# Turning the attention maxima as float32 instead of float16

### What does this kernel compute?

```python
# x: (8, 512, 128); 16 heads of 64; causal attention and a feed-forward part on the same normalised input
xn = _layernorm(x, axis=-1)
q, k, v = (jnp.einsum('ntc,hdc->nhtd', xn, w) for w in (w_q, w_k, w_v))
a = jnp.einsum('nhtd,nhsd->nhts', q, k) / sqrt(64)
a = jnp.where(causal, -jnp.inf, a)          # causal: t < s
a = jax.nn.softmax(a, axis=3)
y = jnp.einsum('nhts,nhsd->nthd', a, v).reshape(8, 512, -1) @ w_o
s = xn @ Win + bin_
h = relu(s[..., None] * W1 + b1)            # 64 x 16 inner values per token
f = ((h * W2).sum(-1) + b2) @ Wout + bout
return x + y + f
```

### What does the change do?

The tile `mx` grows from 8 to 128 columns a pair, the last 120 set to zero once by GpSimd at the start. The float16 tile `mx16`, its semaphore and the VectorE instruction that wrote it are gone, with VectorE's wait for its own last maximum. TensorE waits for the maxima themselves and turns the 128x128 float32 tile with the float32 identity into float32 PSUM; it turned a 128x8 float16 tile before. `max_rows` reads 8 rows of that PSUM and applies the scale and offset while it writes float16 `mrow`; before it was a plain copy of float16. The two thresholds on `consts` go up by one for the new memset.

```diff
@@ -40,6 +40,7 @@
     LIFT = 8.0 * float(np.log(64.0))
     BIG = -1.0e30
     LOWEST = -3.0e38
+    MAXES = CH
     HALF = T // 2
 
 
@@ -201,8 +202,7 @@
         VW = D + 1
         v_hi = sb("v_hi", [P, QUADS, TT, 4, VW], f16)
         v_lo = sb("v_lo", [P, QUADS, TT, 4, D], f16)
-        mx = sb("mx", [P, 2, 2 * TT], f32)
-        mx16 = sb("mx16", [P, 2, 2 * TT], f16)
+        mx = sb("mx", [P, 2, P], f32)
         mrow = sb("mrow", [2 * TT, 2, P], f16)
         p32 = sb("p32", [P, 2, CH * 512], f32)
         p_hi = sb("p_hi", [P, 2, CH * 512], f16)
@@ -224,7 +224,7 @@
 
 
         def turned_to(p):
-            return approx_bank[(CH * p + CH - 1) % 2][0:2 * TT, 0:P // 2].bitcast(f16)
+            return approx_bank[(CH * p + CH - 1) % 2][:, 0:P]
 
         x_in = [sem(f"x_in{n}") for n in range(NB)]
         w_in_qk = sem("w_in_qk")
@@ -244,7 +244,6 @@
         mrow_in = [sem(f"mrow_in{s}") for s in range(SB)]
         approx_done = sem("approx_done")
         max_done = sem("max_done")
-        mx16_done = sem("mx16_done")
         turned = sem("turned")
         mrow_done = sem("mrow_done")
         score_done = sem("score_done")
@@ -387,7 +386,8 @@
 
             pool.memset(v_hi[:, :, :, :, D:VW], 1.0).then_inc(consts, 1)
             pool.memset(wout[:, :, :], 0.0).then_inc(consts, 1)
-            pool.wait_ge(consts, 12)
+            pool.memset(mx[:, :, 2 * TT:P], 0.0).then_inc(consts, 1)
+            pool.wait_ge(consts, 13)
             pool.memset(stack[D:D + 1, :, K_MX, :, :], MSC).then_inc(consts, 1)
 
 
@@ -629,10 +629,6 @@
                                                   mx[:, b, h * TT + i:h * TT + i + 1])
                     at += w
                 last.then_inc(max_done, 1)
-                if c == CH - 1:
-                    dve.wait_ge(max_done, CH * g + CH)
-
-                    V.tensor_scalar(mx16[:, b, :], mx[:, b, :], -1 / MSC, LIFT / MSC, ALU.mult, ALU.add).then_inc(mx16_done, 1)
 
 
             def max_rows(n, p):
@@ -640,7 +636,7 @@
                 dve.wait_ge(turned, g + 1)
                 if positive(g - 1):
                     dve.wait_ge(mrow_in[(p - 2) % SB], 16 * uses(n, p - 2))
-                V.tensor_copy(mrow[:, p % 2, :], turned_to(p)).then_inc(mrow_done, 1)
+                V.tensor_scalar(mrow[:, p % 2, :], turned_to(p)[0:2 * TT, :], -1 / MSC, LIFT / MSC, ALU.mult, ALU.add).then_inc(mrow_done, 1)
 
             def p_low(g, p, c):
                 s = slice(c * 512, (c + 1) * 512)
@@ -794,8 +790,10 @@
                 last.then_inc(approx_done, 1)
 
             def turn_maxima(g, p):
-                pe.wait_ge(mx16_done, g + 1)
-                nc.tensor.transpose(turned_to(p), mx16[:, p % 2, :], id16[:, :]).then_inc(turned, 1)
+                if g == 0:
+                    pe.wait_ge(consts, 14)
+                pe.wait_ge(max_done, MAXES * (g + 1))
+                nc.tensor.transpose(turned_to(p), mx[:, p % 2, :], id32[:, :]).then_inc(turned, 1)
 
             def scores(n, p, c):
 
@@ -854,7 +852,7 @@
                         pe.wait_ge(w_lo_done, 5)
                     job(0, True, *j, x_read=1 if j[:2] == ("Q", 0) else None)
                     if j[:2] == ("V", 1):
-                        pe.wait_ge(consts, 13)
+                        pe.wait_ge(consts, 14)
                         for c in range(2):
                             scores(0, 0, c)
                     if j[:2] in APPROX_MADE:
```

### What does the profiler show before the change?

How to read it: one execution, slowest core, us unless ns; L and a number is a source line. 1 busy time by engine, 2 the same in 40 slices (tenths; PEclk the granted TensorE clock), 3 DMA queues, 4 the chain that set the end, 5 groups by cost and what they waited for, 6 DMA issues and landing times.

```text
span 662.1 us, 21333 instructions
## 1 busy us (share of the span) xinstructions
PE 605.4 (91%) x7312; PEld 418.3 (63%) x7312; DVE 592.7 (90%) x1885; ACT 550.0 (83%) x1043; POOL 458.5 (69%) x521
## 2 busy tenths in 40 slices
PE   2458999999999999999999999999999999999684
PEld 1125676677757776677767776677766676667552
DVE  5887999999989999999999999899999999899832
ACT  3238998889989898889988899789988899789771
POOL 3005697758876697658876598668877598667882
PEclk9679999999999999999999999999999999999998
DMA  9442443244324343344334343434344244433200
GB/s 257 99 95 51 97 98 79 68 98 114 77 71 97 83 113 77 87 96 102 77 83 98 82 102 77 98 81 98 81 98 95 67 101 94 97 73 92 49 1 17
DMA packets 67596, 58.28 MB, mean 88 GB/s; under 512 B 8608, under 2 KB 67104, under 8 KB 67488
## 3 DMA queue, kind: packets, MB, share of 16 engines
q1 hardware_dynamic: 67488, 56.91, 35.9%
HBM read 4.32 MB, written 2.10 MB: 10 GB/s over the span
## 4 chain that ended last, share of the span: by engine, by line
PE 46%; DVE 38%; issue 7%; SPq 3%; POOL 3%; ACT 1%; DMA 0%; DVEq 0%; POOLq 0%; ACTq 0%
PE job L725 15%; PE score L725 12%; DVE approx L628 12%; PE y L725 9%; PE approx L725 5%; DVE qk L598 4%; DVE y L655 4%; DVE mx L628 3%; DVE mx L635 3%; DVE yT L601 3%; DVE p_lo L648 3%; DVE v_lo L594 3%; PE job L760 3%; POOL p_lo L398 1%; SPq L294 1%
## 5 line engine op out<-in xcount | busy, mean ns | idle before, releaser
L398 POOL TENSOR_TENSOR p_lo<-p,p_hi 128x512 f16<-128x512 f32 x256 | 309.2, 1213 | 139.3 <-ACT p_hi L483 139.3
L628 DVE CUSTOM_DVE_ANT_0 approx<-approx,maskb 128x512 f32<-128x512 f32 (+3 forms) x512 | 242.7, 506 | 24.3 <-PE approx L725 22.6
L476 ACT ACTIVATE p<-score 128x512 f32<-128x512 f32 x320 | 192.5, 602 | 56.2 <-PE score L725 50.2
L725 PE MATMUL score<-stack 128*128 128x512 f16 (+7 forms) x1024 | 222.0, 301 | 0.5 <-ACT p L476 0.4
L483 ACT ACTIVATE p_hi<-p 128x512 f16<-128x512 f32 x320 | 204.1, 638 | 1.7
L725 PE MATMUL y<-v_hi,p_hi 128*128 128x65 f16 x1280 | 149.4, 194 | 6.7 <-POOL p_lo L398 4.9
L725 PE MATMUL y<-v_lo,p_hi 128*128 128x64 f16 x1280 | 149.6, 194 | 0.0
L725 PE MATMUL y<-v_hi,p_lo 128*128 128x65 f16 x1280 | 149.5, 193 | 0.0
L725 PEld LDWEIGHTS y<-v_hi,p_hi 128*128 128x128 f16 x1280 | 120.0, 97 | 26.3 <-POOL p_lo L398 6.5
L725 PE MATMUL approx<-stack 128*128 128x512 f16 (+3 forms) x512 | 123.1, 303 | 9.5 <-DMA stack<-qk 6.0
L725 PEld LDWEIGHTS y<-v_lo,p_hi 128*128 128x128 f16 x1280 | 118.5, 98 | 8.0
(11 more groups left out here) (78 smaller groups left out, 959.4 us busy)
## 6 DMA issues: line engine op xcount, KB each, us to landing
stack<-qk SPq DMA_DIRECT2D x384, 128.0 KB, 2.4
xs<-x_dram SPq DMA_DIRECT2D x8, 256.0 KB, 5.6
out_dram<-res SPq DMA_DIRECT2D x8, 256.0 KB, 2.7
stack<-mrow SPq DMA_DIRECT2D x64, 2.0 KB
w_raw<-wqT_dram SPq DMA_DIRECT2D x1, 512.0 KB, 3.8
w_raw<-wkT_dram SPq DMA_DIRECT2D x1, 512.0 KB, 6.0
w_raw<-wvT_dram SPq DMA_DIRECT2D x1, 512.0 KB, 7.0
w_raw<-wo_dram SPq DMA_DIRECT2D x1, 512.0 KB, 8.3
```

The lines of the kernel that those rows point to most:

```text
L398: pool.tensor_tensor(p_lo[:, p % 2, s], p32[:, p % 2, s], p_hi[:, p % 2, s], ALU.subtract).then_inc(p_lo_pool, 1)
L476: nc.scalar.activation(p32[:, p % 2, c * 512:(c + 1) * 512], score_bank[(CH * p + c) % 2][:, :], ACT.Exp, scale=SCALE).then_inc(exp_done, 1)
L628: last = V.tensor_tensor_reduce(src[:, at:at + w], src[:, at:at + w], maskb[:, T - w:T], 1.0, LOWEST, ALU.add, ALU.max, mx[:, b, h * TT + ...
L725: return nc.tensor.matmul(o, l, r, start=start, stop=stop)
```

### What were the times without the change?

| | us | share of the span |
|---|---|---|
| median of the timed runs | 663.2 | |
| profiled execution, its own time | 663.93 | |
| span of its core | 662.1 | |
| PE (TensorE) busy | 605.4 | 91% |
| PE busy in 200 to 350 us and in 350 to 500 us | 147.46 and 147.49 of 150 | 98% |
| DVE (VectorE) busy | 592.7 | 90% |
| ACT (ScalarE) busy | 550.0 | 83% |
| POOL (GpSimd) busy | 458.5 | 69% |
| DVE L635, conversion of the maxima, 64 times | 34.6, mean 540 ns | |
| DVE L643, copy to `mrow`, 64 times | 13.2, mean 206 ns | |
| chain that ended last: PE, DVE, issue | | 46%, 38%, 7% |
| of that chain: DVE mx L635; DVE mx L628 | | 3%; 3% |

### What did the forecast say?

It took TensorE (46%) and VectorE (38% of the chain that ended last) to share the limit. Some 23 us, half taken back, left 11; plus 3 at the ends, less 3 for turn and copy: 652 us, 8 in 10 between 643 and 660.

### Did it help?

Change in run time: -2.5%.

The changed kernel took 647.0 us (median of 4 runs, 646.0 to 648.1) against 663.6 us for the kernel before: a ratio of 0.9749, interval 0.9724 to 0.9773. That is 16.6 us less; the forecast was 11 us less, 652 us, with a range of 643 to 660 us.

What follows compares the result with a forecast made beforehand.

Steps and rivals of the forecast that it cites:

- That it gets faster, because VectorE leads part of the time and the conversion stands in that part: VectorE's conversion of the maxima, 3% of the chain that ended last, about 20 us, goes; faster was given 0.88.
- That TensorE takes half of the gain back: TensorE's own work, 98% busy between 200 and 500 us, takes back half of some 23 us, leaving 11 us.
- the gap of the own wait: VectorE's wait for its own last maximum before the conversion: about 0.1 us on the chain at half of 64 pairs.
- 3 us more come at the start and the end: At the start and end of the kernel, 3 us more gained, on top of the 11 us.
- the float32 turn and the scaled copy cost 3 us: TensorE's turn costs 0.03 to 0.06 us more a pair, the scaled copy out of PSUM under 0.05 us; 3 us together.
- The strongest way to slower: Vanished waits return in full TensorE; a float32 turn costing 0.25 us takes 16 us against 12 gained: 667 us; slower 0.05.

### Why the forecast had the right sign and was too small

**The main cause.** The gain is the time that VectorE's small float32 to float16 conversion was held up by GpSimd. The conversion read and wrote SBUF. When it came while GpSimd was running the subtraction of the low part, or the feed-forward part's addition, it did not end until that had ended: 8 columns took up to 0.97 us, 0.54 us on average, 34.6 us for all 64 pairs. With the conversion kept in the changed kernel and waited for by the turn, the kernel took 664.7 us, as slow as before the change. With only its source exchanged for 8 columns of PSUM, every conversion took 0.17 us, 10.6 us in all, and the kernel took 646.8 us, the same as the changed kernel's 647.0 us. From SBUF, too, the conversions that nothing held took 0.17 us, so PSUM is not the faster source by itself. The 24 us of holding between these two runs are worth 17.9 us of time.

The Trainium skill (SBUF — State Buffer, section "SBUF: two separate sides") says that VectorE and GpSimd take a shared pair of ports by an exclusive lock, held for the whole instruction, when VectorE runs in a two-port mode, or has two SBUF inputs while GpSimd's instruction reads SBUF. The trace agrees with such a lock: a held conversion ended 0.02 to 0.03 us after GpSimd's instruction, and there was no holding once the source was PSUM. The conversion has one SBUF input, so it would have to be the two-port case; no trace here shows in which mode it ran.

**That it gets faster, because VectorE leads part of the time and the conversion stands in that part: right.** VectorE was 38% of the chain that ended last and is 3%. The wait of TensorE ahead of the turn went from 14.5 to 3.7 us. The forecast took the conversion's length from the trace, though, and did not ask why 8 columns should take 0.17 us at one pair and 0.97 us at another; the holding by GpSimd was not in it.

**That TensorE takes half of the gain back: wrong in size.** The forecast took 23 us off the chain (20 us of conversion, about 3 us of gap) and gave half back, because TensorE was 98% busy; this is the step that failed. The distance from the matmul ahead of the turn to the one behind it, summed over the 64 turns, fell from 53.1 to 30.4 us. That is 22.7 us, about what the forecast took off; the span fell by 17.5 us, so some 5 us came back elsewhere, and not 11 us. TensorE was not as full as 98% says. For the same 7312 matmuls the page gives 605.4 us busy before and 596.4 us after, so this sum is not the time that they need. Between 200 and 350 us TensorE was busy for 147.46 us of 150 before and for 149.82 us after, 1.6% more, while a sequence of 8 pairs became 3.3% shorter (75.19 to 72.71 us). Its slack is better read from the distance between turns: at the pairs with a conversion of 0.96 us this fell from 9.93 to 9.34 us, at one with 0.17 us only from 8.91 to 8.71 us.

**That the gap of the own wait is part of it: not seen.** With the wait put back alone the kernel took 648.5 us (645.8 to 649.8), which is not apart from 647.0 us. The conversion's plain 0.17 us with its wait cost nothing measurable either, as the run with the PSUM source shows (646.8 us).

**That 3 us more come at the start and the end: wrong.** The addition of the first sequence's residual on VectorE, which comes after 13 of the 64 turns, starts 2.4 us earlier (154.14 to 151.79 us), no more than the 2.5 us that 8 pairs gain further on. The stretch from the seventh to the eighth such addition is 0.2 us shorter (53.24 to 53.01 us). The gain lies between, 15.0 us over six sequences.

**That the float32 turn and the scaled copy cost 3 us: wrong.** With the conversion put back and waited for, which leaves just these two apart from the kernel before, the ratio was 0.9997 (0.9980 to 1.0014). The turn takes 0.11 us on TensorE's chain, where the float16 one took 0.15 to 0.22 us. The forecast had these same figures, the 0.11 us from another float32 turn, and still added 0.03 to 0.06 us a pair. The copy is 0.07 us longer (278 against 206 ns; the forecast said under 0.05 us) at a place where VectorE now waits 13.7 us anyway.

**The strongest way to slower,** a float32 turn that takes TensorE 0.25 us more a pair, did not occur.

That the two errors on single terms cancel (3 us at the ends, 3 us for the new work) is luck; what is left of the miss, 11 us forecast against 16.6 us measured, is the half that TensorE was to take back.

### What carries over to other kernels?

When a tiny VectorE instruction between SBUF operands has a duration that varies several times over, set its end beside GpSimd's instructions: if the ends coincide, it is being held, and it costs the rest of GpSimd's instruction, not its own length (here up to 0.97 us for 0.17 us of work). Such a step is best folded into a read of PSUM that happens anyway, as here, or given a PSUM source, before any width or type is tuned. And price the slack of the next engine by the distance between two repeats of its work in pairs with and without the delay, not by its busy share.

### What did the runs show of the hardware that was not expected?

- An operand's memory alone is worth 17.9 us: the same VectorE operation on 8 columns, 64 times, took 539 ns on average from SBUF and 166 ns from PSUM, with GpSimd at work beside it (664.7 and 646.8 us). At one pair of the run with the SBUF source, GpSimd's addition began only 0.01 us ahead of the conversion, and that one was not held: it took 0.17 us.
- A held instruction off TensorE's path cost more than one on it. With the conversion unread the kernel took 669.1 us, with the turn waiting for it 664.7 us (ranges 668.3 to 670.2 and 662.8 to 666.2). In the slower one VectorE's low part took 960 ns on average against 803 ns, 10 us in all, and the conversion 583 against 539 ns, 3 us. That the phases of VectorE and GpSimd fall worse when TensorE doesn't wait is a reading of these sums; no run isolates it.
- A float16 turn of an 8-column tile started at the earliest 0.31 us after the approx product ahead of it (31 of 64 turns), a float16 one of 128 columns and the float32 ones of 8 and of 128 columns 0.21 to 0.22 us after it (24, 60 and 60 turns). To the next matmul it was then at the least 0.15 us, 0.06 us and, for both float32 widths, 0.11 us. Why this pairing of type and width alone is late stays open; making the float16 tile wide was worth 0 to 2.4 us (0.9983, 0.9964 to 1.0001).
